# Two expert tiles' results kept on the chip, low-rank products moved to the router, LN2 by halves

**Profiler page.** How to read it: one execution, slowest core, us unless ns; L and a number is a source line. 1 busy time by engine, 2 the same in 40 slices (tenths; PEclk the granted TensorE clock), 3 DMA queues, 4 the chain that set the end, 5 groups by cost and what they waited for, 6 DMA issues and landing times.

```text
span 594.3 us, 13562 instructions
## 1 busy us (share of the span) xinstructions
PE 558.6 (94%) x5398; PEld 355.5 (60%) x5399; DVE 301.9 (51%) x529; ACT 226.2 (38%) x360; POOL 103.5 (17%) x88
## 2 busy tenths in 40 slices
PE   8998999999999999897799999999999999879787
PEld 5765656566565656567555555555555775747574
DVE  1353454545544545437643443443442647786696
ACT  1234434334343343431143343343343036665425
POOL 0002111111021111100222122122111611623002
PEclk9999999999999999986999999999999799999889
DMA  8104051414233150002300010011010810000001
GB/s 328 83 1 186 7 199 35 168 35 169 72 131 138 64 201 2 18 14 67 105 28 28 26 35 26 26 35 35 18 26 19 233 59 3 2 2 1 0 1 67
DMA packets 11467, 40.07 MB, mean 67 GB/s; under 512 B 2089, under 2 KB 5857, under 8 KB 10161
## 3 DMA queue, kind: packets, MB, share of 16 engines
q1 hardware_dynamic: 9617, 34.71, 16.4%
q0 software_dynamic: 1824, 4.98, 2.6%
HBM read 35.23 MB, written 4.46 MB: 67 GB/s over the span
## 4 chain that ended last, share of the span: by engine, by line
PE 76%; DVE 8%; issue 7%; DMA 4%; ACT 3%; POOL 1%; SPq 0%; DVEq 0%; POOLq 0%; ACTq 0%
PE ps L654 15%; PE ps L479 9%; PE ps L549 9%; PE ps L689 8%; PE ps L302 5%; PE ps L504 4%; PE ps L493 3%; PE ps L673 3%; PE ps L529 3%; PE ps L516 2%; DVE arena L1208 2%; PE ps L286 2%; PE ps L454 2%; PE ps L294 2%; PE ps L762 2%
## 5 line engine op out<-in xcount | busy, mean ns | idle before, releaser
L654 PE MATMUL ps<-experts,arena 128*64 x304 | 97.0, 462 | 1.2 <-ACT arena L1007 1.2
L658 PE MATMUL ps<-arena 128*64 128x352 f32 x288 | 91.9, 462 | 0.0
L479 PE MATMUL ps<-hn,arena 128*128 128x480 f32 x192 | 83.8, 579 | 3.6 <-ACT arena L930 1.0
L654 PEld LDWEIGHTS ps<-experts,arena 128*64 128x64 f32 x304 | 40.0, 137 | 42.7 <-issue 37.3
L1187 DVE TENSOR_TENSOR arena<-ps,arena 128x480 f32<-128x480 f32 x32 | 19.5, 652 | 88.0 <-PE ps L493 88.0
L1650 POOL TENSOR_TENSOR arena<-arena,stat 128x960 f32<-128x960 f32 x16 | 28.8, 1800 | 186.5 <-DVE stat L1200 186.5
L479 PEld LDWEIGHTS ps<-hn,arena 128*128 128x128 f32 x192 | 34.4, 189 | 42.6 <-issue 32.9
L302 PE MATMUL ps<-mean_w 128*128 128x128 f32 x360 | 52.9, 312 | 6.9 <-ACT experts L1139 2.9
L549 PE MATMUL ps<-arena 128*128 128x480 f32 x128 | 55.7, 578 | 1.6 <-DMA arena<-w_out_dram 1.6
L302 PEld LDWEIGHTS ps<-mean_w 128*128 128x128 f32 x360 | 50.5, 225 | 9.3 <-issue 4.1
L689 PE MATMUL ps<-experts,arena 128*64 x228 | 53.2, 383 | 0.8 <-DVE arena L1349 0.8
(11 more groups left out here) (224 smaller groups left out, 884.1 us busy)
## 6 DMA issues: line engine op xcount, KB each, us to landing
experts<-experts_dram SPq DMA_DIRECT2D x8, 2176.0 KB, 9.0
arena<-w_qkv_dram SPq DMA_DIRECT2D x8, 512.0 KB, 3.6
arena<-w_out_dram SPq DMA_DIRECT2D x8, 256.0 KB, 2.6
arena<-ys SPq DMA_DIRECT2D x4, 480.0 KB, 6.8
experts<-w_up_dram SPq DMA_DIRECT2D x1, 1024.0 KB, 10.7
experts<-w_down_dram SPq DMA_DIRECT2D x1, 1024.0 KB, 12.7
arena<-x_patches_dram SPq DMA_DIRECT2D x2, 480.0 KB, 5.5
arena<-x_patches_dram SPq DMA_DIRECT2D x1, 960.0 KB, 9.1
```

The source lines that it names most:

```text
L479: mm = pe.matmul(bank(banks[n]), w_qkv[:, k, col:col + P], hn[:, k, c * GC:(c + 1) * GC, 0:GRP], start=(k == 0), stop=(k == DK - 1))
L654: mm = pe.matmul(ps[0:HALF, j, 0:FH], x_T[:, b, k, 0:HALF], experts[:, e, k * 2 * F + j * FH:k * 2 * F + (j + 1) * FH], start=(k == 0), st ...
L658: mm = pe.matmul(ps[HALF:P, j, 0:FH], x_T[:, b, k, HALF:P], up_b[:, k, j * FH:(j + 1) * FH], start=(k == 0), stop=(k == DK - 1))
```

**Old kernel.**

- time, median of 3 (lowest to highest): 595.34 us (592.42 to 596.51)
- the profiled execution: 596.44 us, span 594.3 us
- mean granted TensorE clock: 0.974
- busy: TensorE, VectorE, ScalarE, GpSimd: 94%, 51%, 38%, 17% of the span
- chain that ended last: TensorE, VectorE, issue, DMA: 76%, 8%, 7%, 4%
- load of `ys`: transfers, size, median from issue to landing: 4, 480 KB, 6.8 us

**Reference program.**

```python
def _L0_ffn_ref(x, router_w, w1, v1, w2, bias):      # 8 experts, 2 for each token
    scores = jax.nn.softmax(xt @ router_w, axis=-1)
    expert_weights, expert_idx = jax.lax.top_k(scores, TOP_K)
    h = jax.nn.gelu(jnp.einsum('td,edf->tef', xt, w1), approximate=False) * jnp.einsum('td,edf->tef', xt, v1)
    y = jnp.einsum('tef,efd->ted', h, w2)
    yk = jnp.take_along_axis(y, expert_idx[:, :, None], axis=1)
    out = jnp.sum(expert_weights[:, :, None] * yk, axis=1) + bias
...
def lora_linear(x, w, b, la, lb):                    # layer 1's attention, rank 16
    return x @ w + b + LORA_SCALE * (x @ la @ lb)
...
h = h + _L0_ffn_ref(_layernorm(h, axis=-1), ...)
h = h + _L1_attn_ref(_layernorm(h, axis=-1), ...)    # this layer norm is LN2
h = h + _L1_ffn_ref(_layernorm(h, axis=-1), ...)
```

**Modification.** The results of tiles 17 and 18 are not scattered. `ys` is zeroed at the start of the kernel, and the load of `ys` waits for tile 16's scatter. Each of the two kept tiles is split into three bf16 parts by VectorE and multiplied by a one-hot of its rows' tokens, into the PSUM banks in which the transposes of the loaded rows add up. The low-rank products run in the router on four row groups of TensorE, ScalarE copies them out, and GpSimd adds them to the weights during the expert tiles. LN2 runs one half after the other. ScalarE zeroes `v1B`, GpSimd only the padding of `q1` and the blocks, in smaller pieces; the copies of `q1` write all 128 partitions with a scale that is zero on one half.

```diff
             sp.dma_start(experts[:, 0, :], a["experts"][0]).then_inc(expert_in, 16)
+            sp.wait_ge(zeros_set, 1)
+            sp.wait_ge(tok_done, DK * NC)
+            sp.dma_start(ys[0:TOPK * T, :].rearrange("(t p) d -> p t d", p=TT),
+                         zeros[0:TT, :].unsqueeze(1).broadcast_to([TT, TOPK * NT, D])).then_inc(ys_zeroed, 16)
...
+            sp.wait_ge(rows_stored, 16 * NC)
+            sp.dma_start(lora, a["lora"]).then_inc(lora_in, 16)
             sp.wait_ge(expert_in, 16 * NE)
...
-            sp.dma_start(arena[0:LORA, 512:2048], a["lora"]).then_inc(att1_in, 16)
+            sp.dma_start(token_row, a["token_row"]).then_inc(token_in, 16)
...
+            sp.wait_ge(last_hot_set, 2)
+            sp.wait_ge(up_done, 4 * (NSLOT - 1))
             for b in range(2):
-                sp.wait_ge(y_stored[b], 16 * ((NSLOT + 1 - b) // 2))
+                sp.wait_ge(y_stored[b], 16 * ((NSLOT - 1 - b) // 2))
...
             to_slots(slice(0, 2), ps[:, 6, 0:2 * NSLOT]).then_inc(turned_to_slots, 1)
-            keep_warm(pe, 8)
+            pe.wait_ge(lora_in, 16)
+            pe.wait_ge(rows_copied, 2 * NC)
...
+            low_rank(0, 256)
+            low_rank(1, 256)
+            low_rank(2, 256, n=256)
+            low_rank(3, 256, n=256)
+            low_rank(2, 512, P, 256, 256)
+            low_rank(3, 512, P, 256, 256).then_inc(lora_done, 1)
             pe.wait_ge(gate_hot_set, 1)
...
+            def add_last(c, n, w):
+                rows = HALF if n else P
+                pe.wait_ge(y_split, 3 * n + w + 1)
+                for m in range(DK):
+                    mm = pe.matmul(bank(2 * c + m), y_parts[n][0:rows, w, m * P:(m + 1) * P],
+                                   last_hot[0:rows, n, c * TC:(c + 1) * TC], start=(n == 0 and w == 0),
+                                   stop=(n == 1 and w == 2), skip_group_check=True)
+                return mm
...
+            add_last(0, 0, 0)
+            add_last(1, 0, 0)
             down(NSLOT - 1, 0, both=False)
...
-            keep_warm(pe, 16)
-
-            pe.wait_ge(lora_added, 1)
-            for t in range(NT):
-                if t == 4:
-                    keep_warm(pe, 8)
...
-            for c in range(NC):
-                ln_pe(pe, 2, c, h_after_moe)
-            keep_warm(pe, 4, 0)
+            add_rows(0)
+            add_tail(0)
+            add_rows(1)
+            ln_pe(pe, 2, 0, h_after_moe)
+            add_tail(1)
             ln_pe_var(pe, 2, 0)
-            keep_warm(pe, 4, 0)
+            ln_pe(pe, 2, 1, h_after_moe)
             ln_pe_spread(pe, 2, 0)
+            keep_warm(pe, 6, 0)
             ln_pe_var(pe, 2, 1)
+            pe.wait_ge(lora_added, 6)
...
+            act.wait_ge(lora_done, 1)
+            act.wait_ge(rows_stored, 16 * NC)
+            for i in range(4):
+                act.activation(deltas[i], ps[:, i, :], ACT.Copy, scale=LORA_SCALE).then_inc(lora_copied, 1)
...
+            ln_act_square(act, 2, 0)
+            ln_act_sqrt(act, 2, 0)
+            ln_act_square(act, 2, 1)
+            ln_act_sqrt(act, 2, 1)
+            for n in range(4):
+                act.activation(v1B_flat[:, n * 1024:(n + 1) * 1024].rearrange("p (r d) -> p r d", d=D),
+                               zeros[:, :].unsqueeze(1).broadcast_to([P, 4, D]), ACT.Copy).then_inc(v_zeroed, 1)
...
+            dve.wait_ge(token_in, 16)
+            for n in range(2):
+                t = NSLOT - 2 + n
+                dve.tensor_scalar(last_hot[:, n, :], token_row, row_work[:, 0, t:t + 1], None, ALU.is_equal)\
+                    .then_inc(last_hot_set, 1)
             expert_tile(0, 1, at=1)
...
             expert_tile(NSLOT // 2, 0, at=3)
+            split_y(0, 1)
             copy_turned(NSLOT - 1, 0)
+            split_rest(0, 1)
+            mix(0)
             copy_y(NSLOT // 2, 0)
+            split_y(1, 0)
+            split_rest(1, 0)
+            mix(1)
+            add_moe(0)
+            ln_dve_center(dve, 2, 0, h_after_moe)
...
+            add_moe(1)
...
+            ln_dve_invert(dve, 2, 0)
+            ln_dve_center(dve, 2, 1, h_after_moe)
             dve.tensor_copy(mask1_b, mask1).then_inc(mask1_set, 1)
...
+            ln_dve_scale(dve, 2, 0)
+            ln_dve_invert(dve, 2, 1)
+            ln_dve_scale(dve, 2, 1)
...
+                if 2 < t < 5:
+                    fold_low_rank(t - 3)
             store_rows(NSLOT - 3)
-            store_rows(NSLOT - 2)
-            store_rows(NSLOT - 1)
...
-            pool.memset(q1, 0.0).then_inc(lay_zeroed, 1)
-            pool.memset(v1B, 0.0).then_inc(lay_zeroed, 1)
-            pool.memset(blocks1[0], 0.0).then_inc(lay_zeroed, 1)
+            pool.memset(q1_sets[:, :, :, :, S:16], 0.0).then_inc(lay_zeroed, 1)
+            for n in range(4):
+                pool.memset(blocks1_parts[0][:, n * 512:(n + 1) * 512], 0.0).then_inc(lay_zeroed, 1)
```

More of the change, by code:

```diff
@@ L146, in build @@
         gate_left = cut(5664, 16)[0:TT]
-        before_b = cut(10880, TT // 2).bitcast(BF16)[0:TT]
+        before_b = cut(10400, TT // 2).bitcast(BF16)[0:TT]
+        last_hot = sb("last_hot", [P, 2, T], BF16)
+        zeros = sb("zeros", [P, D])
+        token_row = cut(9344, T)
+        y_parts = [cut(2048, 384).bitcast(BF16).rearrange("p (w d) -> p w d", w=3),
+                   cut(3400, 384).bitcast(BF16).rearrange("p (w d) -> p w d", w=3)]
         row_in = sb("row_in", [P, NSLOT], U32)
@@ L169, in build @@
         w_proj = cut(0, 512).rearrange("p (k n) -> p k n", k=DK)
-        lora_att_a, lora_att_b = arena[0:LORA, 512:768], arena[0:LORA, 768:1536]
-        lora_proj_a, lora_proj_b = arena[0:LORA, 1536:1792], arena[0:LORA, 1792:2048]
-        small1 = cut(12160, 37)
+        lora = cut(512, 768)
+        deltas = [cut(512, 512), cut(1024, 512), cut(1536, 512), hn_flat[:, 1536:2048]]
+        small1 = cut(12160, 39)
         b_qk, b_proj, b_up, b_down = small1[:, 0:4], small1[:, 4:6], small1[:, 6:14], small1[:, 14:16]
         kv_scale, kv_zero, quarter, mask1 = small1[:, 16:17], small1[:, 17:18], small1[:, 18:22], small1[:, 22:37]
+        half = small1[:, 37:39]
         wide = experts[:, :, :].rearrange("p e n -> p (e n)")
@@ L185, in build @@
         v1B = lay(15744, 4096).rearrange("p (g n d) -> p g n d", g=NG, n=NH1 // 2)
+        v1B_flat = lay(15744, 4096)
         sc1 = lay(19840, 1920).rearrange("p (u n k) -> p u n k", u=NU, k=S)
@@ L199, in build @@
         b_v, b_v_levels = cut(2816, 256), cut(3072, 256)
-        inv_scale, q_scale, minus_zero = cut(3328, 1), cut(3329, 1), cut(3330, 1)
-        b_q, b_k = cut(3331, 2), cut(3333, 2)
+        inv_scale, minus_zero, q_scale = cut(3328, 1), cut(3330, 1), cut(3344, 2)
+        b_q, b_k = cut(3346, 4).rearrange("p (f r) -> p f r", f=DK), cut(3333, 2)
         mask1_b = cut(3336, 8).bitcast(BF16)[:, 0:S]
@@ L244, in build @@
         late_zeroed = sem("late_zeroed")
+        zeros_set, ys_zeroed, token_in, last_hot_set = (
+            sem("zeros_set"), sem("ys_zeroed"), sem("token_in"), sem("last_hot_set"))
+        y_left = sem("y_left")
+        y_split, lora_in, lora_copied, v_zeroed = sem("y_split"), sem("lora_in"), sem("lora_copied"), sem("v_zeroed")
         b_v_set, mask1_set, ident_b_set, pt1_copied_late = (
@@ L635, in _, with low_rank @@
             to_slots(slice(0, 2), ps[:, 6, 0:2 * NSLOT]).then_inc(turned_to_slots, 1)
-            keep_warm(pe, 8)
+            pe.wait_ge(lora_in, 16)
+            pe.wait_ge(rows_copied, 2 * NC)
+            def low_rank(i, b_at, a_at=0, at=0, n=512):
+                part = slice(32 * i, 32 * i + 32)
+                return pe.matmul(ps[:, i, at:at + n], lora[part, a_at:a_at + P], lora[part, b_at:b_at + n],
+                                 start=True, stop=True)
+            low_rank(0, 256)
[4 more added lines that the diff above has]
+            low_rank(3, 512, P, 256, 256).then_inc(lora_done, 1)
             pe.wait_ge(gate_hot_set, 1)
@@ L721, in _ @@
             turn_hidden(NSLOT - 1, 0)
-            down(NSLOT - 1, 0, both=False)
[L725 to L731, removed]
@@ new lines, in add_rows, with add_tail @@
+            def add_rows(c):
+                pe.wait_ge(y_mixed, 4 * c + 4)
+                for m in range(DK):
+                    for t in range(4 * c, 4 * c + 4):
+                        pe.matmul(ps[:, 2 * c + m, (t % 4) * TT:(t % 4 + 1) * TT], y_got[0:TT, 0, t, m * P:(m + 1) * P],
+                                  ident[0:TT, 0:TT], start=False, stop=False, skip_group_check=True)
+                add_last(c, 0, 1)
+                add_last(c, 0, 2)
+            def add_tail(c):
+                add_last(c, 1, 0)
+                add_last(c, 1, 1)
+                add_last(c, 1, 2).then_inc(y_turned, 1)
@@ L782, in scores1 @@
                 if u == 0:
-                    pe.wait_ge(lay_zeroed, 3)
+                    pe.wait_ge(lay_zeroed, 5)
                     pe.wait_ge(mask1_set, 1)
@@ L1059, in copy_q1 @@
                     for r in range(2):
```

(95 more changed lines are left out.)

**After the run.** New time over old: 0.9934, so faster.

| | before | after |
|---|---|---|
| time, median of 20 | 597.12 us | 592.26 us |
| ratio, 95% interval | | 0.9934 (0.9905 to 0.9963) |
| the profiled execution, its span | 596.44, 594.3 us | 595.17, 593.4 us |
| DMA in the chain that ended last | 4% | 0% |

The kernel became 0.7% faster. It was profiled a second time, beside other kernels, and timed there at 0.9975 (0.9935 to 1.0016) of the kernel before, an interval that holds 1. The ratios are of executions within 1.5% of the fastest of the same kernel, and so differ from the quotients of the medians.

A forecast was written before the change was run, and what follows sets the result against it. A chain of transfers, not arithmetic, was taken to set the time between the last tile and layer 1. First scores some 6 us sooner, less 0.8 us for one-hots and token row, gave 590.0 us, range 586.5 to 594.0.

The forecast's parts named there:

- The main cause: Between last expert tile and layer 1's attention: 13.4 us of store, issue and load leave the path.
- 7.5 us sooner at the projection: Layer 1's first projection, at 484.48 us before, was to start about 7.5 us sooner.
- 1.5 that ScalarE gives back: Before layer 1's first scores: four zeroing copies, 4.3 us in all, leave scores some 6 us sooner, projection 7.5.
- 0.8 in the first expert tile: First expert tile: the one-hots and the wait for the token row may cost 0.8 us together.
- LN2 by halves: LN2 before layer 1's projection: the second half's mean, centring, square and variance add an estimated 4 us of serial work.
- the 1.43 of row sums: After the last tile: VectorE's second set of four row sums, 1.43 us, stays ahead of the residual add.
- The conversions of the last tile: After the last expert tile: four dependent conversions, about 1.6 us by estimate, stand in place of the transfers.
- its way to a slower end: Late low-rank weights in router, conversions stalled behind GpSimd's memsets: together over 6 us, ending at 597 us; slower, chance 0.05.
- The low-rank work in the router: Router: the low-rank work should mostly fit in waits; no size of its own given.

**Why the prediction was right, and which of its terms were wrong.**

**The main cause, as forecast.** The kernel is 0.7% faster because the last two tiles' results no longer go through DRAM. Before, 13.4 us of store, issue and load stood between the last eviction and the row sums. With the two tiles stored again and all else changed, the time from the start of the last eviction to layer 1's first projection grew from 21.44 to 32.48 us, and the kernel took 1.0171 (1.0084 to 1.0258) of the time before, where the changed one took 0.9934 (0.9905 to 0.9963). The forecast of 590.0 us stood against 595.34, 0.9% faster; measured was 592.26 against 597.12, 0.8% by medians, 0.7% by the ratio. The total held, but not its terms, and so in part by luck: 7.5 us sooner at the projection, less 1.5 that ScalarE gives back and 0.8 in the first expert tile, make 5.2; in the two profiles of the changed kernel the stretches that the change touches are together only 0.5 and 1.9 us shorter (the projection 3.5 and 3.8 sooner after the last eviction, the router 2.7 and 1.6 longer, the expert tiles 0.3). Over all executions the gain was 3.9 us (2.1 to 5.7) in the first timing and 1.5 (-1.0 to 3.9) in the second. Where the rest of the 3.9 lies stays open: executions of one kernel differ, the changed one's from 589.0 us at a mean granted clock of 0.981 to 599.7 at 0.965, and a profile shows one of them.

**The projection, forecast 7.5 us sooner after the last eviction, came 3.5 and 3.8 us sooner** in the two profiles of the changed kernel, and 5.3 in the one profile with LN2 by halves, no idle products added there, in which the clock did not fall. The terms given (13.4 saved, less 1.6 for conversions and 4 for LN2) make 7.8, and 6.4 if the 1.43 of row sums counts as new; 7.5 is neither. Three terms were off:

- *The conversions of the last tile, put at 1.6 us.* They took 2.2 us in the first profile and 3.3 in the second, because casts run into GpSimd's memsets: in four of five profiles of kernels with the memsets in that place the first cast lasted 1.92 or 1.93 us and ended 0.14 us behind the last memset. With the memsets moved behind the splitting it took 0.29, and all four conversions 1.7 us from the end of the eviction: the estimate was right for the conversions alone. The prediction had the memsets only in its way to a slower end.
- *LN2 by halves, put at 4 us of serial work.* From the end of the row sums to the projection lay 9.6 us before, and 17.4 and 16.0 after. But the halves are the smaller part: with LN2 whole it was still 13.6. The difference of 4 us was a term that the sum left out, TensorE's additions of the second half: eight row additions of 2.04 us and ten one-hot products of 2.29, which stand between the row sums and the first mean (4.16 us with LN2 whole, 0.32 before). Before, the first half had passed under the load, each transpose began behind its own row sum, where the additions now wait for all four sums of their half, and the rows were transposed in half the records. The order by halves itself costs about 1 us at full clock (14.5 against 13.6), not 4.
- *The clock, not in the sum.* In three of the four profiles with LN2 by halves and no idle products added in its wait (the one with all tiles stored among them) the granted clock fell to 0.50 in the first variance or right behind it, and the second mean took 3.4 to 3.6 us in place of 1.86. From the first mean to the projection it is worth 1.5 to 3.2 us (13.2 to 15.0 against 11.7). In the fourth it did not fall, so it is likely, not certain. With six idle products in the wait, or with LN2 whole and its idle products, it stayed at 1.00 through LN2 in three of three. Before the change the clock fell too, but in the wait for the load.

**"The low-rank work in the router should mostly fit in waits" was right of the work and wrong of its place.** The products took 1.15 us in a gap and waited for nothing. But they replaced eight idle products, and then TensorE stood still for 2.58 us. The granted clock fell to 0.50, and ten more idle products, which stand ahead of the first expert tile, took 4.62 us in place of 2.48. From the counts to the first expert product it took 1.6 to 2.7 us more in five of five profiles; with the eight products back it took 15.43 us, against 15.42 before. The 0.8 us forecast for making the one-hots and waiting for the token row in the first expert tile did not come: from the first expert product to the transposes ahead of the last tile's down product it is 163.86 us before and after. The expert tiles are 0.33 us longer only behind that, where the first four one-hot products stand.

**ScalarE's zeroing, put at 1.5 us given back, cost 0.15.** From the first projection to the first scores' bias product it is 10.64 us before and 10.79 after. ScalarE's four copies took 3.88 us, but TensorE's projections ended at 496.04 us and the ScalarE copies that the scores wait for at 495.78; ScalarE was filled up to the limit, not beyond.

**With three losses taken out, trace and time agree.** With the router's products back, LN2 whole and the memsets moved, the projection comes 7.45 us sooner after the last eviction (24.95 to 17.50), the router is as before, and the kernel takes 0.9872 (0.981 to 0.9934) of the time before, 7.6 us less, and 1.0% less than the changed kernel beside it. That 7.45 is near the forecast 7.5 is luck: LN2 is whole there, so the 4 us for the halves are not in it, and the row additions and one-hot products that the prediction left out take about as much. Which of the three is worth how much in time was not resolved: two of them alone gave intervals that overlap with the changed kernel's, and the memsets were not moved alone. Their sizes are read from the traces.

**What to carry to other kernels.**

When a wait is taken out, look at what stood in it. Here a low clock, memsets and the first half of the next stage had all been free there, and each became a cost. Where shorter work takes the place of idle products, look at the wait behind it: here eight idle products behind the low-rank work brought the router from 17.05 to 18.10 us back to 15.43. And a path that keeps data on the chip has to be charged with all that the data passes through, here splitting, row additions and one-hot products, not only with its conversion.

**What the runs showed of the hardware.**

**A cast on VectorE waited for a whole row of memsets on GpSimd.** In four of five profiles a cast of 128x256 from f32 to bf16 that began 0.20 us behind the first of four memsets ended 0.14 us behind the last (1.92 us; alone 0.29). With the memsets later, four sums of two SBUF inputs ran at their 1.43 us beside them. In the fifth profile the cast came between them: 0.52 us, and the memsets took 2.26 in place of 1.98. The kernel before has the same, hidden under the load: a cast of 128x15 that takes 0.17 us after the change took 2.55 there and ended 0.06 us behind the second of two memsets. The Trainium skill, in "SBUF — State Buffer", section "Who interferes with whom", says that a VectorE cast in a two-port mode and a GpSimd instruction lock each other out of a shared port pair for a whole instruction, and that a sum of two SBUF inputs does not contend with an instruction that only writes. The traces agree that the cast is held and the sum is not; that the cast ran in a two-port mode no run here shows, and it was held by four memsets in a row, not by one.

**The same products differ by almost 3 us from one execution to the next.** The 32 records of the router's logits took 3.43 us in three profiles of the changed kernel and its variants and 6.42 in three others, with the granted clock at 0.50; in the seventh they took 3.62, and before the change 3.49. They stand ahead of everything that these kernels change in the router, and with the products around them they put the counts product anywhere from 273.5 to 280.0 us. The spread of 6.5 us is larger than the effect of the change, so that two single executions cannot be compared here by their total time.
